# Triangle layers: a split fp16 projection replaced by an fp32 projection in 32-row quarters of TensorE, with the output constant accumulated by TensorE

## What was changed

Projection: no high and low parts and no scaling of the weights. The centred, scaled group is turned in fp32 (strips of four rows, 32 channels each, so a row occupies 32 partitions), a 1.0 is added when it is kept, and each row is projected by one fp32 matmul of 32 partitions by 160 columns, two rows of a set on neighbouring quarters. Centring writes its rows into permuted slots, so that the four rows of a set lie on two quarters of two strips. Gates and operands of a set are stored with the four rows innermost. Output constant: a vector `spread` is turned, and TensorE adds it times the constant to the mixed output in PSUM; all passes that added it to x are gone.

```diff
-                def high(g):
-                    act.activation(piece(g, 0), by_row(group(centred, g)), ACT.Copy, bias=Z_SCALE).then_inc(s["high"], 1)
-                def low(g):
-                    dve.scalar_tensor_tensor(piece(g, 1), by_row(group(centred, g)), Z_SCALE, piece(g, 0),
-                                             ALU.add, ALU.subtract).then_inc(s["low"], 1)
-                    src = ps[:, set_bank(t):set_bank(t) + 2, 0:FOLDED].rearrange("p b (r n) -> p b r n", r=2)
-                    act.activation(dst, src[:, :, :, 0:GATES], ACT.Sigmoid, scale=undo[n][:, 0:1]).then_inc(s["gated"], 1)
+                    src = ps[:, set_bank(t):set_bank(t) + 2, 0:2 * PROJ].rearrange("p b (k n) -> p n k b", n=PROJ)
+                    dst = gate_set(t).rearrange("p (n k b) -> p n k b", k=2, b=2)
+                    act.activation(dst, src[:, 0:GATES, :, :], ACT.Sigmoid).then_inc(s["gated"], 1)
+                def keep_z(g):                      # VectorE: groups 0, 1, 2, 4, 6; ScalarE: 3, 5, 7
+                        dve.tensor_scalar(group(z_strips, g), z_bank(g), 1.0, None, ALU.add).then_inc(s["z_kept_vector"], 1)
-                    dst = ab[:, :].rearrange("p (c r) -> p r c", r=SIDE)[:, t * SET_ROWS:(t + 1) * SET_ROWS, :]
-                    dve.tensor_tensor(dst, lin, gate, ALU.mult).then_inc(s["operands"], 1)
+                    dst = ab[:, :].rearrange("p (c r) -> p c r", r=SIDE)[:, :, t * SET_ROWS:(t + 1) * SET_ROWS]
+                    dst = dst.rearrange("p c (k b) -> p c k b", b=2)
+                    dve.tensor_tensor(dst, lin[:, GATES:PROJ, :, :], gate, ALU.mult).then_inc(s["operands"], 1)
...
                 def project(t):
-                    for b in range(2):
-                        out, k = bank(set_bank(t) + b, FOLDED), 2 * t + b
-                        rows = stacks[:, k * 128:(k + 1) * 128]
-                        pe.matmul(out, rows, w_high[:, :], start=True, stop=False)
-                        last = pe.matmul(out, rows, w_low[:, :], start=False, stop=True)
+                    pair, half = divmod(t, 2)
+                    for k in range(2):
+                        for b in range(2):
+                            rows = slice((2 * half + b) * CH, (2 * half + b + 1) * CH)
+                            last = pe.matmul(ps[:, set_bank(t) + b, k * PROJ:(k + 1) * PROJ],
+                                             strip(z_strips, 2 * pair + k)[rows, :], w_folded[rows, :],
+                                             start=True, stop=True)
...
-                    link(pool.tensor_tensor(by_row(gate_const[:, :]), gate_out(g), const, ALU.mult))
-                    pool.tensor_tensor(group(x, g), group(x, g), gate_const[:, :], ALU.add).then_inc(s["const_added"], 1)
-                for g in CONST_VECTOR[n]:           # layer 1: groups 6 and 7, on VectorE
-                    link(dve.tensor_tensor(by_row(part), gate_out(g), const, ALU.mult))
-                    dve.tensor_tensor(group(x, g), group(x, g), part, ALU.add).then_inc(s["const_added_vector"], 1)
...
                 rsqrt(rstd[:, :], var[:, :], newton[:, :])
                 dve.sem_inc(rstd_out, 1)
+                dve.scalar_tensor_tensor(spread[:, :], var[:, :], float(RPS), rstd[:, :], ALU.mult, ALU.mult)\
+                   .then_inc(spread_ready, 1)
-                if n == 0:
-                    split_weights(1)
...
+                def add_const(g):
+                    rows = slice(g // 2 * CH, (g // 2 + 1) * CH)
+                    pe.matmul(bank(g), spread_turned[rows, :], const_rows[rows, g % 2 * BANK:(g % 2 + 1) * BANK],
+                              start=False, stop=True, skip_group_check=True).then_inc(s["const_mixed"], 1)
+                pe.transpose(bank(LAST, SIDE), spread[:, :], identity).then_inc(spread_flipped, 1)
+                pe.wait_ge(spread_kept, TRIANGLES.index(n) + 1)
+                for g in CONST_ORDER:               # 0, 2, 4, 6, 1, 3, 5, 7
+                    if g == LAST:
+                        mix_out(LAST)
+                    add_const(g)
```

More of the change, by code:

```diff
@@ L35 @@
 SUM_BANK = 3
+LAST = GROUPS - 1
+CONST_ORDER = (0, 2, 4, 6, 1, 3, 5, 7)
 GATES = 3 * CH
 PROJ = GATES + 2 * CH
-PAIRS = SIDE // 2
-PPG = PAIRS // GROUPS
 SET_ROWS = 4
@@ L67, in triangle @@
     def triangle(layer, biased):
-        put(f"w_in{layer}", FOLDED)
+        put(f"w_in{layer}", PROJ)
         put(f"w_out{layer}", 128)
@@ L72, in triangle @@
         if biased:
-            put(f"bias_in{layer}", FOLDED)
+            put(f"bias_in{layer}", PROJ)
             put(f"bias_out{layer}", CH)
@@ L161, in build @@
         gate_rstd = ab[:, 0:FREE]
+        spread = newton
         shifted = centred
@@ L166, in build @@
         outs = ab[:, FREE:FREE + 5 * BANK]
-        scaled_in, biased_in = (part_sums[:, i * FOLDED:(i + 1) * FOLDED] for i in range(2))
-        scaled_out, biased_out = part_sums[:, 2 * FOLDED:2 * FOLDED + 128], part_sums[:, 2 * FOLDED + 128:2 * FOLDED + 128 + CH]
+        scaled_in, biased_in = (part_sums[:, i * PROJ:(i + 1) * PROJ] for i in range(2))
+        scaled_out, biased_out = part_sums[:, 2 * PROJ:2 * PROJ + 128], part_sums[:, 2 * PROJ + 128:2 * PROJ + 128 + CH]
         extra_wide = gates[:, FREE:2 * FREE]
@@ L199, in out_group, with z_bank @@
             return outs[:, (g % 5) * BANK:(g % 5 + 1) * BANK]
-        def stack_bank(g):
-            return bank(g % 2).bitcast(fp16)
+        def z_bank(g):
+            return bank(g % 2)
         def set_bank(t):
@@ L240, in build @@
         rstd_out = sem("rstd_out")
+        const_spread = sem("const_spread")
+        spread_ready = sem("spread_ready")
+        spread_flipped = sem("spread_flipped")
+        spread_kept = sem("spread_kept")
         def wait_new(engine, n, g):
@@ L253, in wait_scaled, with wait_z, gate_set, by_set @@
                 engine.wait_ge(S[n]["scaled"], sum(i not in POOL_SCALED[n] for i in range(g + 1)))
-        def wait_stack(engine, n, g):
-            if g in STACK_VECTOR[n]:
-                engine.wait_ge(S[n]["stack_kept_vector"], STACK_VECTOR[n].index(g) + 1)
-            else:
-                engine.wait_ge(S[n]["stack_kept"], sum(i not in STACK_VECTOR[n] for i in range(g + 1)))
+        def wait_z(engine, n, g):
+            if g in Z_VECTOR:
+                engine.wait_ge(S[n]["z_kept_vector"], Z_VECTOR.index(g) + 1)
+            else:
+                engine.wait_ge(S[n]["z_kept"], sum(i not in Z_VECTOR for i in range(g + 1)))
+        def gate_set(t):
+            return gates[:, t * SET_ROWS * GATES:(t + 1) * SET_ROWS * GATES]
         def gate_out(g):
-            return by_row(gates[:, g * RPG * GATES:(g + 1) * RPG * GATES], GATES)[:, :, 2 * CH:GATES]
+            sets = gates[:, g * RPG * GATES:(g + 1) * RPG * GATES].rearrange("p (t n r) -> p t r n", r=SET_ROWS, n=GATES)
+            return sets[:, :, :, 2 * CH:GATES]
+        def by_set(t):
+            return t.rearrange("p (t r c) -> p t r c", r=SET_ROWS, c=CH)
         def scale_group(engine, g):
@@ L269, in build @@
             S[n] |= {k: sem(f"{k}{n}") for k in (
-                "normed", "normed_pool", "centred", "squared", "guess_ready", "rstd_ready", "scaled", "scaled_pool", "high", "low",
-                "stacked", "stack_kept", "stack_kept_vector", "projected", "gated", "operands", "const_added", "const_added_vector",
-                "product", "tri_kept", "gate_scaled", "tri_turned", "tri_strips", "mixed_out",
+                "normed", "normed_pool", "centred", "squared", "guess_ready", "rstd_ready", "scaled", "scaled_pool",
+                "z_turned", "z_kept", "z_kept_vector", "projected", "gated", "operands",
+                "product", "tri_kept", "gate_scaled", "tri_turned", "tri_strips", "mixed_out", "const_mixed",
                 "out_scaled")}
@@ L391, in triangle @@
                                 mask_operands(pool, g, CH + half * (CH // 2), CH // 2).then_inc(masked, 1)
[L394 to L398, removed]
-                    link(pool.tensor_tensor(by_row(gate_const[:, :]), gate_out(g), const, ALU.mult))
-                    pool.tensor_tensor(group(x, g), group(x, g), gate_const[:, :], ALU.add).then_inc(s["const_added"], 1)
+                pool.wait_ge(weights_kept, TRIANGLES.index(n) + 1)
+                rows = const_rows[:, :].rearrange("p (i c) -> p i c", c=CH)
+                pool.tensor_tensor(rows, same_channel[:, 0:CH].unsqueeze(2).to_broadcast([128, CH, CH]),
+                                   c_out[n][:, :].unsqueeze(1).to_broadcast([128, CH, CH]), ALU.mult).then_inc(const_spread, 1)
                 if n == 0:
@@ L408, in triangle @@
                     gate = gates[:, bass.ds(g * RPG * GATES, RPG * GATES)]
[L409 to L412, removed]
+                    gate = gate.rearrange("p (t n r) -> p t r n", r=SET_ROWS, n=GATES)[:, :, :, 2 * CH:GATES]
+                    r = rstd[:, bass.ds(g * RPG, RPG)].rearrange("p (t r) -> p t r", r=SET_ROWS)
```

(107 more changed lines are left out.)

120 lines of the change are left out of this document (28 added, 92 removed).

## The computation

```python
zn = layernorm(z, ln_in_w, ln_in_b)                      # over 32 channels
a = sigmoid(zn @ Wga + bga) * (zn @ Wla + bla)
b = sigmoid(zn @ Wgb + bgb) * (zn @ Wlb + blb)
k = einsum('bimc,bmjc->bijc', a, b)                      # 32 products of 128x128
out = sigmoid(zn @ Wgo + bgo) * (layernorm(k, ln_o_w, ln_o_b) @ Wlo + blo)
x = x + out
```

## Baseline

| what | before |
|---|---|
| median of the timed runs | 324.08 us |
| profiled execution: its time, its span | 325.32 us, 323.4 us |
| mean granted TensorE clock | 0.952 |
| PE busy | 260.7 us (81%) |
| DVE busy | 265.9 us (82%) |
| ACT busy | 184.3 us (57%) |
| POOL busy | 206.1 us (64%) |
| chain that ended last | DVE 37%, PE 24%, POOL 17%, ACT 9%, issue 8% |
| DVE L699, a pass over 128x512 (input 128x512) | 676 ns |

### Its profile

One profiled execution on the slowest core, in us unless ns is written; L12 is line 12 of the kernel. 1 busy time (PEld: TensorE's weight loads), 2 busy tenths in 40 slices (PEclk: granted clock), 3 DMA queues, 4 the chain that ended last, 5 costly groups with the idle time before them and its releaser, 6 DMA issues.

```text
span 323.4 us, 5716 instructions
## 1 busy us (share of the span) xinstructions
PE 260.7 (81%) x1862; PEld 207.5 (64%) x1862; DVE 265.9 (82%) x594; ACT 184.3 (57%) x330; POOL 206.1 (64%) x253
## 2 busy tenths in 40 slices
PE   2889788899967987778899377979769977889980
PEld 1768554599955774445899277954258844459870
DVE  1589988969999899999999985368986988887993
ACT  2508888668433387866664253135453868859430
POOL 1322689998394407995995960089944078997096
PEclk9979999999997999999999859999996999999995
DMA  7400000000000000000000000000000000000024
GB/s 245 189 0 3 1 2 0 3 0 2 0 1 2 0 0 2 0 3 0 2 1 2 0 0 0 2 2 0 0 2 0 0 3 0 2 0 2 1 99 162
DMA packets 2761, 5.93 MB, mean 18 GB/s; under 512 B 304, under 2 KB 432, under 8 KB 2736
## 3 DMA queue, kind: packets, MB, share of 16 engines
q1 hardware_dynamic: 2448, 4.93, 4.2%
q10 hardware_dynamic: 288, 0.68, 0.7%
HBM read 3.51 MB, written 2.10 MB: 17 GB/s over the span
## 4 chain that ended last, share of the span: by engine, by line
DVE 37%; PE 24%; POOL 17%; ACT 9%; issue 8%; DMA 2%; POOLq 1%; ACTq 1%; DVEq 0%; SPq 0%
DVE ab L738 4%; DVE strip_raw L720 4%; DVE part_sums L784 4%; ACT gates L513 4%; PE ps L951 4%; POOL ab L412 3%; PE ps L939 3%; PE ps L1006 3%; PE ps L1129 2%; DVE sums L699 2%; DVE stats L654 2%; PE ps L1046 2%; POOL strip_raw L452 2%; POOL centred L267 2%; DMA x<-x_grid 2%
## 5 line engine op out<-in xcount | busy, mean ns | idle before, releaser
L1006 PE MATMUL ps<-w_high,square 128*128 128x320 f16 x192 | 53.9, 300 | 12.9 <-DVE ab L738 11.2
L513 ACT ACTIVATE gates<-ps,undo 128x384 f32<-128x384 f32 x96 | 52.8, 582 | 17.8 <-PE ps L1007 17.1
L738 DVE TENSOR_TENSOR ab<-ps,gates 128x256 f32<-128x256 f32 x96 | 52.5, 601 | 8.9 <-ACT gates L513 8.3
L1007 PE MATMUL ps<-w_low,square 128*128 128x320 f16 x192 | 53.6, 299 | 0.0
L412 POOL TENSOR_TENSOR ab<-gates,rstd x22 | 28.1, 1308 | 18.5 <-DVEq L820 18.5
L1006 PEld LDWEIGHTS ps<-w_high,square 128*128 128x128 f16 x192 | 18.6, 97 | 31.1 <-DVE ab L738 19.4
L939 PE MATMUL ps<-params,x 128*128 128x128 f32 x96 | 20.1, 375 | 16.0 <-POOL x L417 5.0
L399 POOL TENSOR_TENSOR gate_const<-gates,c_out 128x512 f32<-128x512 f32 x22 | 30.4, 1380 | 2.7
L400 POOL TENSOR_TENSOR x<-x,gate_const 128x512 f32<-128x512 f32 x22 | 29.1, 1323 | 1.7
L951 PE MATMUL ps<-params 128*128 128x256 f32 x104 | 30.0, 435 | 0.0
L939 PEld LDWEIGHTS ps<-params,x 128*128 128x128 f32 x96 | 15.8, 194 | 19.5 <-DVE x L843 6.6
(11 more groups left out here) (162 smaller groups left out, 659.2 us busy)
## 6 DMA issues: line engine op xcount, KB each, us to landing
x<-x_grid SPq DMA_DIRECT2D x8, 256.0 KB, 6.4
x_new_grid<-x SPq DMA_DIRECT2D x8, 256.0 KB, 2.2
params<-params_dram SPq DMA_DIRECT2D x1, 713.0 KB, 7.8
params<-params_dram ACTq DMA_DIRECT2D x1, 598.5 KB, 6.2
params<-params_dram ACTq DMA_DIRECT2D x1, 64.0 KB, 4.0
```

What stands on the lines that cost most here:

```text
L513: act.activation(dst, src[:, :, :, 0:GATES], ACT.Sigmoid, scale=undo[n][:, 0:1]).then_inc(s["gated"], 1)
L738: dve.tensor_tensor(dst, lin, gate, ALU.mult).then_inc(s["operands"], 1)
L1006: pe.matmul(out, rows, w_high[:, :], start=True, stop=False)
L1007: last = pe.matmul(out, rows, w_low[:, :], start=False, stop=True)
```

## Measured

New time over old: 1.109, so slower.

The changed kernel takes 359.44 us (median of 4, 358.58 to 362.56) against 324.32 us for the kernel before on the same chip: a ratio of 1.109, 95% interval 1.101 to 1.117. It is 35 us slower; 304 was forecast. Where full-height work was mixed in ahead of every set, one of two executions took 389.86 us at a lower mean clock (0.899) and is set aside; the other, 362.15 us at 0.975, is used.

A forecast was written before the change was run, and what follows sets the result against it. ScalarE's sigmoids and copies were to set a floor of some 20.5 us a projection stretch. From 324 us, 16 for stretches and start-ups, 5 for the constant and 3 for the weight split go, 4 return: 304 us, range 291 to 322.

The forecast's parts named there:

- TensorE's 21 us a stretch: Projection stretches: two quarter matmuls side by side give TensorE about 21 us, level with ScalarE; held likelier than no overlap.
- The slow rival: Projection: quarters do not run side by side, TensorE needs 38 us a stretch, about 356 us; 0.12 for any slower result.
- The gain of 4 to 4.5 us a stretch: Three projection stretches of 26 us: each falls to 21.5 to 22 us as VectorE's low and ScalarE's high pass go.
- The start-up: Start of each projection stretch: 1 us less, since a group no longer passes high and low before it is turned.
- The faster operands: VectorE's operands, 601 ns for 256 elements: longer contiguous writes may shorten them, which only makes ScalarE the limit.
- The constant: Layer 1: VectorE's passes for the constant leave the chain, 5 us gained; GpSimd's lost constant passes were off the chain.
- the longer way of the output: Every output waits for spread, its transpose, a copy and the constant's matmuls: 1.5 us a layer charged, 4 us lost.
- The weight split: Layer 0's end: splitting layer 1's weights goes, 1.4 us for the low weights and about as much around it, 3 us.

## Review

### Why the prediction was wrong

It was on the wrong side: 304 us was forecast, in a range of 291 to 322, and 359.4 measured.

**The main cause is TensorE's clock.** In each triangle the projection now runs in matmuls over 32 of the 128 partitions (quarter height). After the first three of its 32 sets of four rows TensorE idles for 5.6 us, the granted clock falls from 1.00 to 0.50 (2.4 to 1.2 GHz), and the quarter-height matmuls never bring it back, though TensorE is busy all the time for 34 us: 32 matmul records (an fp32 matmul is two) take 3.85 us, 0.12 us each, where the first 24 took 1.35 us at full clock, 0.056 each. The span between VectorE's first and last operands grows from 26.6, 29.2 and 27.0 us in the three layers to 35.7 us in each, 24.3 us in all, and the following turns and products start slow. With the pause filled by full-height matmuls whose output is not used, the kernel took 334.5 us beside 325.5. With a little more of such work behind every full-height turn of a group, and so clock 1.00 in all three projections, it took 330.4 us beside 325.1 for the kernel before: 29 of the 35 us are back. With the same matmuls made full height by zero weights, and the pause left in, the clock came back within about 6 us and stayed (the time was 369.8 us, as these matmuls did not run side by side). The pause is thus where the clock fell, and quarter-height matmuls did not raise it again. Filling the pause alone was not enough: the clock still fell near the end of layer 0 and for the last 152 of layer 3's 256 projection records. Whether it is the height of these matmuls or their running side by side that counts is open. The Trainium skill, "TensorE: Matmul & The Clock Gate", section What's actually happening, says the gate follows how busy TensorE has been of late; the fall in the pause agrees, but the 34 us at 0.50 with PE fully busy show that busy time alone does not decide it.

**The step that failed: TensorE's 21 us a stretch, two quarter matmuls side by side at full clock, no more than ScalarE's time.** The clock was a term that the prediction put at nothing: every row of its sum was taken at 1.00, and it did not ask what clock the new matmuls would be granted. The kernel before kept that clock with full-height fp16 matmuls and with filler matmuls, some of which the change takes out. TensorE alone was the limit, 34 us without a gap behind the pause. The overlap was right: 0.056 us a record at full clock against 0.136 us for one over all 128 partitions, a rate 2.4 times as high. The clock cancelled it: 0.12 us.

**The slow rival had the time, not the mechanism.** Quarters that do not run side by side were to give 356 us, near the measured 359.4. They did run side by side, so the nearness is luck. Half the speed by a missing overlap and half the speed by the clock give the same total; the granted clock, and the same record at 0.056 us before the pause and 0.12 us behind it in one trace, tell them apart.

**The gain of 4 to 4.5 us a stretch was too large even at full clock.** A stretch is the projection of one layer, taken here from VectorE's first to its last operands, and works through eight groups of 16 rows. The forecast was 21.5 to 22 us from 26; measured before were 26.6, 29.2 and 27.0. With the pause filled, the stretch of layer 1, all at clock 1.00, took 25.6 us against 29.2 before, 3.7 less, and layer 0's 25.1 against 26.6, though it ended on half clock. A group took 3.2 us (6.38 us for two) where 21.5 us for eight groups meant 2.7. TensorE is the busiest there, 17.1 of 19.5 us against ScalarE's 12.6: each turn of a group in full-height form between quarter matmuls costs some 0.5 us beyond its own work (the change of form there and back, and the overlap that the sets on both sides lose), and PE waits about 0.4 us for operands now and then. The change of form was not in the sum.

**The start-up was to be 1 us shorter a layer, and is 1.6 to 1.9 us longer.** In both traces the reason can be read, though no run tests it: with the first chunk of 1/sigma cut from three groups to two, VectorE waits 3.2 us for GpSimd ahead of its first operands. These 3.2 us are also the larger part of TensorE's pause of 5.6 us. What was forecast for the start-up did come, on TensorE alone: without the high and low parts the first set starts 10.3 us after centring begins in place of 13.8. VectorE is not ready for it, and the pause is the longer for that.

**The faster operands: right.** They fell from 601 to 422 ns and the gates from 582 to 493 ns, with four rows innermost. Neither VectorE nor ScalarE was the limit any more.

**The constant: the net was nearly right, its terms were not.** The sum had 5 us gained where VectorE no longer adds the constant in layer 1, and 4 lost to the longer way of the output: 1 us less. With this part alone on the kernel before, 326.4 us beside 325.5, 0.9 more. Every output group now waits until seven groups have been mixed, then for a turn, a copy and the constant's matmuls: in that kernel VectorE waits 16.2 us for them over three layers, more than the 4 us charged. But by then GpSimd's gate scaling is nearly done, and VectorE's 15 additions into x take 680 ns in place of 993, 4.7 us less in all. From the first product on, that kernel took 1.6 us more in layer 0 and 2.7 us more at the end of layer 3.

**The weight split: 3 us at layer 0's end did not show.** From the first product to layer 1's centring took 40.1 us before, 41.7 with the constant moved and the split kept, and 42.7 in the changed kernel, where the split is gone. What did show is 2.8 us at the start: centring begins at 20.2 in place of 23.0 us. Some 2.2 of them are there before any splitting, when the statistics of x are put together (14.25 in place of 16.41 us): x lands 0.5 us sooner, its turns take 3.9 in place of 4.5 us, and the folding of the weights, now half as wide, takes 1.0 in place of 1.8 us.

### What to carry to other kernels

Ask of every TensorE change what clock it will be granted: a pause of 5.6 us followed by matmuls over 32 partitions left the array at half speed for the rest of the stage, and read as "100% busy". A quarter form pays only in long runs, since each break for full-height work cost some 0.5 us; put filler, if any, where TensorE is in the full form already. And when an elementwise step is regrouped (here chunks of three groups into two), look at whose result the next piece waits for.

### What the runs showed that was not expected

- Matmuls over 32 partitions at 100% busy do not raise a granted clock of 0.50 (34 us in each of three layers), and at 1.00, with the pause filled, they held it for 22 us in one layer and to the end in another, and lost it in the third 9 us after the same filler. What decides between these is open.
- A break in the quarter matmuls for full-height work costs about 0.3 us on the way there and 0.2 us back (0.74 us for eight quarter records instead of 0.45; 0.42 for two full-height ones instead of 0.22). About 0.1 us of it is overlap between sets that is lost, the rest the change of form.
- An fp32 addition of 128x512 on VectorE took 993 ns on average beside GpSimd's gate scaling, and 680 ns in the kernel before with only the constant moved, where it comes later and the two hardly meet. The Trainium skill, "SBUF — State Buffer", section Who interferes with whom, calls the port pair that the two engines share an exclusive lock; these means are in line with that, and no run here isolated it.
